# A recommendation tower on 8 cores: TensorE's warm-up on another operand, and layer 2's stages moved in the unit order

## What was changed

The warm-up reads `ring_sb`, a 128 by 288 array of a doubled identity that is ACT's first load, and waits for that load alone; it has 12 matmuls of 256 columns in place of 3 of 512. The sums of layer 2 (`PE_S`) stand two units later in all steps, four in step 1. In step 0 `PE_G` also moves by one unit and `ACT_R` by one; in step 1 `ACT_Z1` moves by two, `PE_G` and `DVE_V` by three and `ACT_R` by four; elsewhere `ACT_R` moves by two. `DVE_R` moves by two. ACT's `direct_layer0` of step 2 stands two units later.

```diff
-WARM_UP = 3
+WARM_UP = 12
...
-    ACT_Z0, ACT_Z1, ACT_R, ACT_SUM = 3, 3, 6, 6
+    ACT_Z0, ACT_SUM = 3, 6
+    ACT_Z1 = [3, 5] + [3] * (STEPS - 1)
+    ACT_DIRECT = [2, 2, 4] + [0] * (STEPS - 3)
+    ACT_R = [7, 10] + [8] * (STEPS - 2)
     CHUNKS = [rows // J for rows in R]
-    PE_G, PE_S = 2, 3
-    DVE_V, DVE_R = 5, 15
-    END_OF_SEQ = len(SEQ) + max(DVE_R, ACT_R) + 1
+    PE_G, PE_S = [3, 5] + [2] * (STEPS - 2), [5, 7] + [5] * (STEPS - 2)
+    DVE_V, DVE_R = [5, 8] + [5] * (STEPS - 2), 17
+    END_OF_SEQ = len(SEQ) + max(DVE_R, *ACT_R) + 1
...
-                    if q == END[0][s] + (ACT_Z0 if s else 0) + (2 if s < BY_ACT else 0):
+                    if q == END[0][s] + (ACT_Z0 if s else 0) + ACT_DIRECT[s]:
                         direct_layer0(s)
-                    if q == END[1][s] + ACT_Z1:
+                    if q == END[1][s] + ACT_Z1[s]:
                         finish_layer1(s)
...
-                    if q == END[1][s] + DVE_V:
+                    if q == END[1][s] + DVE_V[s]:
                         layer2_products(s)
...
             def keep_warm(n):
                 for _ in range(n):
-                    nc.tensor.matmul(S[:, :], wf_b[:, 0, :], w0_b[:, :, :].rearrange("p t o -> p (t o)"),
+                    nc.tensor.matmul(S[:, 0:2 * P], ring_sb[:, 0:P], ring_sb[:, 0:2 * P],
                                      start=True, stop=True)
...
-            pe.wait_ge(w0_in, 16 * 4)
+            pe.wait_ge(ring_in, 16)
             keep_warm(WARM_UP)
...
-                    if q == END[1][s] + PE_G:
+                    if q == END[1][s] + PE_G[s]:
                         layer2_weights(s)
-                    if q == END[1][s] + PE_S:
+                    if q == END[1][s] + PE_S[s]:
                         layer2_sums(s)
```

More of the change, by code:

```diff
@@ L599, in _ @@
                         sum_direct(s, q - END[1][s] - ACT_SUM)
-                    if s < STEPS - 1 and 0 <= q - END[1][s] - ACT_R < GROUPS[s]:
-                        finish_layer2(s, q - END[1][s] - ACT_R)
+                    if s < STEPS - 1 and 0 <= q - END[1][s] - ACT_R[s] < GROUPS[s]:
+                        finish_layer2(s, q - END[1][s] - ACT_R[s])
             finish_top()
```

## What the kernel has to compute

```python
e = stack([tbl_f[ids[:, f]] for f in range(32)], axis=1)        # (2048, 32, 32)
h = e
for i, (W, b) in enumerate(((W0, b0), (W1, b1), (W2, b2))):     # 128, 128 and 1 outputs
    z = einsum('bhd,bmd,ohm->bod', h, e, W.reshape(O, H, 32))
    z = relu(z + b[None, :, None])
    if i < 2:
        h, direct = z[:, :64], z[:, 64:]
    else:
        direct = z
    directs.append(direct)
z = sum(concatenate(directs, axis=1), axis=-1)                  # (2048, 129)
h = relu(concatenate([z, dense_ctx], axis=1) @ W_top1 + b_top1)
h = relu(h @ W_top2 + b_top2)
y = h @ W_top3                                                  # (2048, 1)
```

## The kernel as it stood

| | us |
|---|---|
| median of 3 runs | 318.79 (317.12 to 318.80) |
| the profiled execution | 320.33 |
| its span, slowest core (core 3) | 318.5 |
| spans of the 8 cores | 310.2 to 318.5 |
| busy on core 3: PE, DVE, ACT, POOL | 300.7, 277.5, 210.0, 89.1 |

### Profiler output for the unedited kernel

The page is one execution under the profiler, slowest core; times in us unless marked ns, Lnnn a source line. Parts: engine busy times, 40 slices in busy tenths (PEclk is TensorE's granted clock), DMA queues, the critical chain, the costliest instruction groups (busy, mean ns, idle before and its releaser), DMA issues.

```text
span 318.5 us, 3498 instructions; the slowest of 8 cores (310.2 to 318.5 us)
## 1 busy us (share of the span) xinstructions
PE 300.7 (94%) x982; PEld 172.8 (54%) x982; DVE 277.5 (87%) x254; ACT 210.0 (66%) x717; POOL 89.1 (28%) x81
## 2 busy tenths in 40 slices
PE   0969999997999999999999999999999999989997
PEld 0644555543555655555556554565556555555476
DVE  2337998956999999999999899999999999989961
ACT  1036176676828569956995599757995599549942
POOL 4654048860004830183008600582010001000000
PEclk9969999997999999999999999999999999999999
DMA  6339492189386947493658448572857000920000
GB/s 128 106 71 254 153 308 103 56 242 327 153 310 222 269 108 231 191 270 104 182 216 217 129 119 325 119 224 56 316 189 223 0 1 0 264 67 0 1 0 2
DMA packets 16646, 49.81 MB, mean 156 GB/s; under 512 B 2977, under 2 KB 8370, under 8 KB 12914
## 3 DMA queue, kind: packets, MB, share of 16 engines
q1 hardware_dynamic: 12898, 44.45, 43.1%
q0 software_dynamic: 3008, 4.20, 6.2%
q10 hardware_dynamic: 720, 0.93, 1.3%
HBM read 43.48 MB, written 2.95 MB: 146 GB/s over the span
## 4 chain that ended last, share of the span: by engine, by line
PE 41%; DVE 23%; issue 13%; DMA 11%; ACT 9%; ACTq 1%; POOL 0%; DVEq 0%
PE Z_even L849 20%; DMA hs<-hs 9%; PE Z L849 9%; DVE raw L699 8%; DVE plain L699 7%; DVE low L708 6%; ACT hs L501 2%; PE Z_odd L849 2%; ACT direct L542 2%; PE Z_odd L954 2%; ACT high L492 2%; PE GS L941 1%; DMA wf_b<-wfb 1%; PE Z_even L892 1%; PE GS L954 1%
## 5 line engine op out<-in xcount | busy, mean ns | idle before, releaser
L492 ACT ACTIVATE high<-raw 128x1024 fp32r<-128x1024 f32 (+2 forms) x68 | 67.9, 1004 | 67.4 <-DVE raw L699 58.4
L458 POOL DMA_INDIRECT gath<-table,rows_sb x64 | 81.9, 1279 | 36.7 <-issue 16.5
L708 DVE TENSOR_TENSOR low<-raw,high 128x1024 fp32r<-128x1024 f32 x60 | 73.4, 1223 | 7.3 <-ACT high L492 7.1
L849 PE MATMUL Z_even<-plain,w_sb 128*128 128x512 f32 x152 | 71.4, 604 | 0.5 <-issue 0.5
L849 PE MATMUL Z<-plain,w_sb 128*128 128x512 f32 x128 | 60.2, 612 | 2.9 <-DVE plain L699 2.9
L699 DVE TENSOR_TENSOR plain<-xs,hs 128x1024 f32<-128x1024 f32 (+2 forms) x38 | 51.3, 1360 | 6.5 <-ACT hs L501 3.8
L849 PE MATMUL Z_odd<-plain,w_sb 128*128 128x512 f32 x120 | 55.1, 592 | 0.0
L542 ACT ACTIVATE direct<-direct 128x32 f32<-128x32 f32 x224 | 48.3, 217 | 0.7
L441 POOL DMA_DIRECT2D hs<-hs x12 | 6.5, 543 | 141.6 <-ACT hs L501 141.6
L699 DVE TENSOR_TENSOR raw<-xh,hs 128x1024 f32<-128x1024 f32 x37 | 44.5, 1221 | 0.0
L849 PEld LDWEIGHTS Z_even<-plain,w_sb 128*128 128x128 f32 x152 | 28.9, 192 | 27.4 <-issue 24.9
(11 more groups left out here) (90 smaller groups left out, 289.0 us busy)
## 6 DMA issues: line engine op xcount, KB each, us to landing
xs<-fields_scratch SPq DMA_DIRECT2D x14, 1024.0 KB, 10.1
xh<-fields_scratch SPq DMA_DIRECT2D x14, 1024.0 KB, 7.8
y<-fields_scratch SPq DMA_DIRECT2D x7, 512.0 KB, 6.0
xf<-fields_scratch SPq DMA_DIRECT2D x7, 512.0 KB, 9.1
fields_scratch<-gath SPq DMA_DIRECT2D x21, 128.0 KB, 2.0
hs<-hs POOLq DMA_DIRECT2D x6, 384.0 KB
gath<-table,rows_sb POOLq DMA_INDIRECT x64
w_sb<-w SPq DMA_DIRECT2D x1, 1024.0 KB
```

Of the source, the lines that this page charges most:

```text
L458: nc.gpsimd.indirect_dma_start(gath[:, slot, g * D:(g + 1) * D], None, table, bass.IndirectOffsetOnAxis(rows_sb[:, at:at + 1], 0))\
L492: nc.scalar.activation(to, src, ACT.Copy).then_inc(high_done, 1)
L708: nc.vector.tensor_tensor(low[:, place, 0:w], raw[:, of, 0:w], high[:, place, 0:w].bitcast(f32), ALU.subtract).then_inc(low_done, 1)
L849: last = nc.tensor.matmul(Z[:, cols], weights, features[:, cols], start=(at + k == 0), stop=end and k == len(passes) - 1)
```

## On the chip

Change in run time: +1.7%.

The kernel after takes 324.06 us (median of 4 runs, 322.28 to 325.21) where the kernel before took 318.80 in the same comparison: a ratio of 1.0171, 95% interval 1.0109 to 1.0233. It is slower, by 5.3 us.

The account below looks back on a forecast made before the run. The prediction took PE and DVE together to bound the kernel. It summed 0.75 + 2.3 + 0.5 + 1.1 = 4.6 us of gain, from 318.8 to 314.2 us, between 310.8 and 318.0 in 8 cases of 10.

Parts of the forecast that it names:

- an earlier start: Warm-up before the first selection: begun earlier, it leaves the gathered rows as the limit; 0.5 to 1 us gained, 0.75 summed.
- two waits of step 1: Step 1: PE's 2.02 us for the layer-1 result and DVE's 2.54 us for a high part go; 2.3 us summed.
- the half clock behind one of them: Step 1, PE's half clock after its stand: removing it gains up to 1 us, 0.5 us summed.
- PE's waits for DVE's products: Sums of layer 2: PE's 2.2 us in three stands; products ready two units later, half counted, 1.1 us.
- only a stall of DVE and PE at once is sure to reach the end: After the first 80 us: with both engines busy, only their joint stall or a later first-step start surely counts; no size.
- the rival: Start: short warm-up ends before the rows, PE's clock falls; some 5 us lost, 320.5 us; chance of over 0.5% slower 0.07.

## Review

### Why the prediction was wrong

The forecast was 314.2 us, 4.6 us faster; the kernel became 5.3 us slower, 324.06 against 318.80 us. Its sum had three gains: an earlier start (0.75 us), two waits of step 1 and the half clock behind one of them (2.3 + 0.5), and PE's waits for DVE's products (1.1).

**The main cause was not in the sum.** The change also moves ACT's ReLU of layer 2 from 6 to 8 units behind layer 1. It is done in eight pieces, one a unit, and the last two came to stand around ACT's writing of the hidden features, where ACT was already late: 2.2 us for the hidden features and 1.1 us for the direct part lie there ahead of a high part that DVE awaits. The forecast put this move at nothing, without a reason. The two pieces take 0.52 us each, the high part came 1.17 us later (5.53 instead of 4.36 us behind the high part ahead of the pieces), and DVE stood 1.5 instead of 0.3 to 0.4 us for it in five steps. A full step went from 33.91 to 35.08 us. With this move alone made in the kernel before, the step took 35.08 us and the kernel 322.15 (318.40 beside it); with it alone undone in the kernel after, the step took 33.92 us and the kernel 318.21 (318.15 beside it). Four steps of 1.17 us more and one of 1.05 (34.78 to 35.83 us, with the move alone) make 5.7 us, and the mean span of the cores rose by 5.9 us with the move alone, though the slowest core's time rose by 3.75 only; the longer steps are enough for the whole 5.3. The forecast looked at awaited results (are they there when PE asks?) and not at what stands around the ReLU's new place on an in-order engine.

The Trainium skill, Perfetto Trace Analysis, section "Tensor Engine Instruction (MATMUL, LD_WEIGHTS)", says that "ACT/DVE/GPSIMD are strict FIFO"; the trace agrees, as on the slowest core the high part that DVE waited for started at 168.67 us, right behind the ReLU piece of 168.15. The Trainium skill, ScalarE: Activation LUTs, section "What ACT_TABLE_LOAD costs", gives an ACTIVATE with a pointer bias as 280 ns + 0.833 ns an element, an estimated 307 ns for 32 elements, nearly all of it fixed cost. The trace has a little less, 0.28 us for a piece, and 0.20 us more for the read of its sum.

**That only a stall of DVE and PE at once is sure to reach the end was wrong.** A wait of DVE alone counts in full, and ACT feeds DVE in each step: over four full steps DVE's idle time grew from 1.4 to 6.1 us and the steps by 4.6, while PE's idle time grew only from 0.2 to 2.0 us. ACT's 66% busy hid this: its busy time hardly changed (210.0 and 208.9 us), and with two pieces of 0.52 us at the wrong place the step grew by 1.17 us.

**Later sums, forecast at 1.1 us of gain, gave none.** PE's stands for DVE's product did go on the slowest core (2.2 us before, in three stands of 0.3, 0.6 and 1.3 us at 52.7, 181.2 and 284.0 us, so only one of them in the four full steps behind step 3; on two other cores they were 0.5 us or less in all). But with the ReLU at 6 units the step is 33.92 us with the sums at 5 and 33.93 with them at 3 (medians of the cores); so these stands were not on the path that sets the step. With the sums back at 3 in the kernel after, PE stood 0.5 us a step for DVE and the step stayed at 35.09 us.

**The start was sized right, but its gain is not seen in the time.** The twelve matmuls took 6.9 us and ended at 10.9 us on the slowest core, within the 10 to 12.5 forecast, and the selections begin 0.9 us earlier on the mean (11.5 for 12.4 us), within the 0.5 to 1 forecast. Yet ACT's result of step 0's layer 1 begins at 44.6 us on the mean, before at 44.4. With the new warm-up alone it began at 43.6, and the kernel took 318.86 us, with 318.40 for the kernel before, a ratio of 1.0032 (0.9983 to 1.0081) that excludes a gain of more than about 0.5 us; the forecast had taken an earlier start as sure to reach the end. On the slowest core the chain after goes through the load of the next step's fields, 9.92 us from 23.61, and not through PE. Where the gain goes on the other cores stays open: the start of this result lies up to 7 us apart among the cores of one execution. Nor did the rival come true that was given for a slower result, a clock that falls between warm-up and selections: a gap of 0.8 us kept it at the full level.

**The waits of step 1 went, and another took their place.** PE's 2.02 and DVE's 2.54 us are zero in the kernel after. From the result of step 0 to that of step 2, the one core without a new stand took 55.9 us, where the cores took 58.3 to 58.9 before (this core 58.3): 2.4 to 3.0 us less, for 2.3 + 0.5 forecast. But the mean of the cores went only from 58.6 to 57.8: DVE now comes to the far fields of step 2 before their load has landed and stands there on seven of eight cores, up to 3.33 us; before, on one, for 0.28. DVE starts 0.08 us behind the landing each time. The stand is there in all kernels with the moves in steps 0 and 1, and gone (at most 0.21 us) in the two without them. The half clock moved as well: before, four of eight cores fell to 0.50 behind PE's stand in step 1; after, none did there, but the slowest had 0.50 from 86 to 88 us, behind a stand of PE of 1.26 us. As the slowest core counts, nothing was left: with the moves of the full steps undone, the kernel took 319.90 us, with 318.15 for the kernel before.

A smaller cost: the interval from step 4 to 5, in which DVE places layer 2's results, is 34.3 us in the two kernels with that placing two units later and the ReLU at 6, and 33.95 before (medians of the cores). It occurs once and was not isolated.

### What to carry to other kernels

When a stage is moved along an in-order engine, price its new neighbours: list what that engine does at the new place and who waits for the next thing behind it. Pieces of 0.52 us that cost nothing between idle stretches cost their full length ahead of an operand that the bounding engine awaits, in every step. And before counting a removed stand as gain, look for the load that the faster engines will reach first, on the slowest core.

### What the runs showed of the hardware

The load of the far fields, 8.1 us to landing in the median of the page after (10.3 for the near ones), took 16.5 and 18.1 us in step 2, where its two parts were issued at 63.75 and 64.58 us behind the other loads of that step, with the DMA engines at a share of 0.98 to 1.00 from 72 to 80 us (core 4, after). The start of the load, and so of the work behind it, spread over 6.4 us among the cores of one execution (59.23 to 65.62 us), though all run the same program.

TensorE's granted clock was halved on some cores after a stand and not on others. Before, PE stood 1.93 to 2.02 us in step 1 on all eight cores, and on cores 0, 3, 4 and 5 the clock then fell to 0.50 or 0.51 (core 3: 0.51 from 76 to 78 us), while on cores 1, 2, 6 and 7 it stayed at 1.00. At the start, after, core 3, it was 0.50 from 20 to 22 us after 2.96 us of idle time; core 1 before, idle 1.25 us at that place, stayed at 1.00. Core 3, the slowest before, was idle 2.89 us there and had 0.50 from 18 to 24 us. ACT's first result of layer 1 begins at 42.6 to 48.6 us among the cores of that execution, though their full steps differ by 0.25 us at most.
